# Fewer, wider matmuls in a seven-product linear layer with LoRA: products of one bank, a product accumulated onto another, and sums split over VectorE and ScalarE

## The chip, the cores and the metric

The kernel runs on one core of one Trainium2 chip. The metric is the device time of one execution in microseconds (us). Before the change it is 739.07 us, the median of three runs (739.04, 739.07 and 739.59). One execution was also taken by the hardware profiler: it took 739.53 us, of which 737.7 us lie between its first and its last instruction (the span).

## The reference

The input `x` has 128 sequences of 64 rows and 1024 columns, in float32. Each sequence has an adapter number from 0 to 23. With `A` (1024 x 16) and `B` (16 x 1024) of that adapter:

```python
base_out = einsum('bti,oi->bto', x, W) + b          # W is 1024 x 1024
lora_h   = einsum('bti,bir->btr', x, A)
lora_out = einsum('btr,bro->bto', lora_h, Bm)
out      = x + base_out + lora_out * 2.0
```

## The kernel before, in words

**Tiles and pairs.** Two sequences make a tile of 128 rows, and two tiles make a pair. There are 32 pairs, and the main loop does one pair in each of its passes, here called windows (`window(p, b)`). The first two and the last two windows are written out, the others are a loop. Windows do not begin and end together on the engines: each engine has its own instruction stream, and semaphores alone order one against another.

**Seven products.** The two tiles' rows, the two halves of the input columns and the two halves of the output columns form a 2 x 2 block product, which is done in Strassen's way (Winograd's form) with seven half-size products in place of eight. They run on TensorE in this order: `A11_B11` (P1), `S1_T1` (P5), `A12_B21` (P2), `A22_T4`, `S2_T2`, `S4_B22`, `S3_T3`. The four output blocks are C11 = P1 + P2, C12 = P1 + P5 + `S2_T2` + `S4_B22`, C21 = P1 + `S2_T2` + `S3_T3` + `A22_T4`, C22 = P1 + `S2_T2` + `S3_T3` + P5. The kernel lets TensorE do some of these additions: `S2_T2` accumulates onto P1's banks, `S3_T3` onto the same, `S4_B22` onto P5's.

**Each product.** An operand in float32 is split in a high part (float32r, `x_hi`, `TA_hi`, `TB_hi`) and the rest (`x_lo`, `W_lo`), and high x high, high x low and low x high are summed. A product has four contraction steps (`KH`), and `step` issues six matmuls for each, two of 256 columns for every one of the three terms (L672, L676, L679), so 24 to a product. Every matmul loads its own 128 x 128 weights. The products of `A11_B11`, `S1_T1`, `A12_B21` and `A22_T4` also carry the columns of LoRA's `A`: their second matmul of a term has 320 or 288 columns instead of 256. The other three (right operand in `TB_hi`) have no such columns.

**LoRA's second half.** The columns of `A` give `lora_h` in pieces; ScalarE copies them to `h_parts` (`copy_h`, L401), VectorE adds and transposes them in `h_split` (L515 to L529) into `hT`, and `lora` (L708) multiplies `hT` with `B_split`, two matmuls of 256 for each output block. Three blocks are done in the middle of `S4_B22` (`lora_rest`), the fourth (`lora_22`) after the next window's `A11_B11`.

**PSUM.** The eight banks are four slots of two banks; a product fills 256 columns of both banks of a slot (and LoRA's columns behind those of the second). Slots X and Y change places between even and odd windows, Z and V do not.

**Taking results out.** ScalarE copies P1, P5, U2 (P1 + `S2_T2`) and U3 (U2 + `S3_T3`) to `held` (`copy_out`, L395), and VectorE adds each of them to a slot (`sum_out`, L537), once for every output block, into `out_sb`. GpSimd then adds `x` to `out_sb` by an accumulating DMA (L318) and stores it (L320), one tile after the other.

**Other work in a window.** VectorE transposes the next pair's x blocks (`turn_x`, L471), forms Strassen's sums of them (`sum_x`, L480), the low parts (`x_low`, L486; `A_low`, L500; `B_low`, L507) and the difference of the A's (L492). ScalarE makes the high parts (`x_high`, L374; `A_high`; `B_high`, L388, twice a window). The sync engine's queue loads x blocks, A and B.

**Order.** It is written out by hand, one list to an engine. In `window`, TensorE waits before each product for what frees its slot, and in `operands_of` for its operands. VectorE's list is: C21's sum, `x_low(S3_T3)`, C22's sum, `turn_x`, `B_low`, `sum_x`, A's difference, `h_split`, four `x_low`, `A_low`, `x_low(S2_T2)`, C11's sum, `x_low(S4_B22)`, C12's sum. The last window has lists of its own (`last_window`, `last_product` with L759). Ahead of the windows stands the preparation of W: transposes by TensorE (`turn_W`, L768) and subtractions by matmuls of 512 columns with a negative identity as weights (`take_off`, L778), then `W_high` and `W_low` (L626).

## Time and profile before

| what | value |
|---|---|
| median of three runs | 739.07 us |
| profiled execution | 739.53 us |
| its span | 737.7 us |
| mean granted TensorE clock | 0.996 |
| TensorE matmul busy | 720.6 us (98%), 5792 instructions |
| VectorE busy | 583.6 us (79%), 971 instructions |
| ScalarE busy | 372.7 us (51%), 624 instructions |
| GpSimd busy | 107.9 us (15%), 148 instructions |
| DMA engines busy | q0 39.4%, q1 39.1% of 16 engines' span |

How to read it: the page gives for each engine the time in which it had an instruction running; matmuls overlap, so the busy time of TensorE says that it is never empty, not how fast it goes. For that the starts of successive matmuls are read from the timeline. The chain that ended last is followed from the last instruction back to what released each step. In the rows below PE is TensorE, PEld its weight loads, DVE VectorE, ACT ScalarE, POOL GpSimd, and L672 is line 672 of the kernel.

### The profile page before, as it was taken

How to read it: one execution, taken by the hardware profiler on the slowest of the kernel's cores; microseconds unless marked ns; L12 is line 12 of the kernel's file. 1: busy time of each engine (PE TensorE's matmuls, PEld its weight loads, DVE VectorE, ACT ScalarE, POOL GpSimd, SP SyncE). 2: the span in 40 equal slices, each digit the busy share in tenths (PEclk: the TensorE clock that was granted, in tenths of full speed). 3: DMA queues.
4: the chain of work that ended last, by engine and by line, in shares of the span. 5: the costliest groups of instructions: out<-in, count | busy, mean ns of one | idle time of the engine just before them, and what ended most of it. 6: DMA issues, size and time to landing. Idle time of an engine off the chain costs nothing.

```text
span 737.7 us, 18701 instructions
## 1 busy us (share of the span) xinstructions
PE 720.6 (98%) x5792; PEld 718.0 (97%) x5792; DVE 583.6 (79%) x971; ACT 372.7 (51%) x624; POOL 107.9 (15%) x148
## 2 busy tenths in 40 slices
PE   6699999999999999999999999999999999999997
PEld 6689999999999999999999999999999999999997
DVE  1798778877877887787788788788778778877874
ACT  3575444555544555554455555445555444555541
POOL 1611101111110111111011111011111101111110
PEclk9999999999999999999999999999999999999999
DMA  9335788997778898788889878878977787996754
GB/s 284 87 77 118 144 183 175 188 186 151 163 165 164 172 189 172 156 164 160 169 183 185 159 163 171 160 165 191 185 150 171 164 160 170 194 180 145 166 152 128
DMA packets 227817, 121.92 MB, mean 165 GB/s; under 512 B 206931, under 2 KB 207444, under 8 KB 227798
## 3 DMA queue, kind: packets, MB, share of 16 engines
q0 software_dynamic: 18000, 65.54, 39.4%
q1 hardware_dynamic: 209794, 56.13, 39.1%
q8 instruction: 10, 0.16, 0.1%
q14 instruction: 9, 0.07, 0.0%
q10 hardware_dynamic: 4, 0.01, 0.0%
HBM read 88.09 MB, written 33.55 MB: 165 GB/s over the span
## 4 chain that ended last, share of the span: by engine, by line
PE 96%; DVE 1%; DMA 1%; ACT 1%; POOL 0%; issue 0%; POOLq 0%
PE acc L672 31%; PE acc L679 30%; PE acc L676 29%; PE acc L708 4%; PE acc L768 2%; DMA W_lands<-in_L_cond_W 1%; DVE W_lo L626 1%; PE acc L778 1%; PE acc L759 0%; POOL x_sum L347 0%; DVE x_turned L471 0%; ACT TA_hi L433 0%; DVE TA_hi L500 0%; ACT x_hi L374 0%; ACT TB_hi L433 0%
## 5 line engine op out<-in xcount | busy, mean ns | idle before, releaser
L676 PE MATMUL acc<-W_lo,x_hi 128*128 128x256 f32 x1784 | 356.8, 282 | 0.0
L676 PEld LDWEIGHTS acc<-W_lo,x_hi 128*128 128x128 f32 x1784 | 295.4, 195 | 0.0
L672 PE MATMUL acc<-TA_hi,x_hi 128*128 128x256 f32 (+1 forms) x1024 | 219.7, 295 | 0.8 <-DVE W_lo L626 0.8
L679 PE MATMUL acc<-TA_hi,x_lo 128*128 128x256 f32 (+1 forms) x1024 | 213.2, 288 | 0.0
L395 ACT COPY held<-acc 128x512 f32<-128x512 f32 x127 | 74.6, 587 | 204.1 <-PE acc L679 204.1
L672 PEld LDWEIGHTS acc<-TA_hi,x_hi 128*128 128x128 f32 x1024 | 167.5, 195 | 1.2 <-DVE W_lo L626 1.2
L679 PEld LDWEIGHTS acc<-TA_hi,x_lo 128*128 128x128 f32 x1024 | 160.9, 196 | 0.0
L537 DVE TENSOR_TENSOR out_sb<-acc,held 128x512 f32<-128x512 f32 x126 | 86.8, 689 | 83.8 <-PE acc L708 43.9
L679 PE MATMUL acc<-TB_hi,x_lo 128*128 128x256 f32 x760 | 153.0, 283 | 0.0
L672 PE MATMUL acc<-TB_hi,x_hi 128*128 128x256 f32 x760 | 152.9, 282 | 0.0
L388 ACT ACTIVATE B_split<-B_raw 32x2048 fp32r<-32x2048 f32 x64 | 122.6, 1916 | 0.8
L672 PEld LDWEIGHTS acc<-TB_hi,x_hi 128*128 128x128 f32 x760 | 120.2, 195 | 0.0
L679 PEld LDWEIGHTS acc<-TB_hi,x_lo 128*128 128x128 f32 x760 | 119.7, 195 | 0.0
L374 ACT ACTIVATE x_hi<-x_sum 128x512 fp32r<-128x512 f32 x96 | 60.2, 628 | 78.8 <-PE acc L679 75.9
L318 POOL DMA_DIRECT2D out_sb<-in_x x62 | 55.6, 897 | 237.9 <-DVE out_sb L537 237.0
L320 POOL DMA_DIRECT2D out<-out_sb x62 | 34.2, 552 | 357.1 <-DMA out_sb<-in_x 350.9
L486 DVE TENSOR_TENSOR x_lo<-x_turned,x_hi 128x512 fp32r<-128x512 f32 x125 | 83.2, 686 | 1.0
L374 ACT ACTIVATE x_hi<-x_turned 128x512 fp32r<-128x512 f32 x128 | 81.1, 634 | 3.2 <-DVE x_turned L471 2.4
L471 DVE STREAM_TRANSPOSE x_turned<-x_blk 128x1024 f32<-128x1024 f32 x64 | 75.6, 1220 | 0.1
L507 DVE TENSOR_TENSOR B_split<-B_raw,B_split 32x2048 fp32r<-32x2048 f32 x32 | 73.0, 2281 | 2.6 <-ACT B_split L388 1.6
L486 DVE TENSOR_TENSOR x_lo<-x_sum,x_hi 128x512 fp32r<-128x512 f32 x93 | 63.6, 684 | 0.0
L401 ACT COPY h_parts<-acc 128x64 f32<-128x64 f32 x128 | 27.0, 211 | 52.1 <-PE acc L679 52.1
(64 smaller groups left out, 439.1 us busy)
## 6 DMA issues: line engine op xcount, KB each, us to landing
x_blk<-in_x SPq DMA_DIRECT2D x256, 128.0 KB, 6.0
out<-out_sb POOLq DMA_DIRECT2D x63, 512.0 KB, 4.0
out_sb<-in_x POOLq DMA_DIRECT2D x62, 512.0 KB, 6.1
A_raw<-in_L_cond_lora_As SPq DMA_DIRECT2D x128, 64.0 KB, 3.8
B_raw<-in_L_cond_lora_Bs SPq DMA_DIRECT2D x128, 64.0 KB, 2.1
W_lands<-in_L_cond_W SPq DMA_DIRECT2D x2, 1024.0 KB, 6.3
out_sb<-in_L_cond_W SPq DMA_DIRECT2D x1, 1024.0 KB, 5.5
held<-in_L_cond_W SPq DMA_DIRECT2D x1, 1024.0 KB, 7.9
```

The source lines that it names most:

```text
L318: pool.dma_start(out_sb[:, n], tile_of(x_tiles, p, n), accum_op=ALU.add).then_inc(added[n], 16)
L320: pool.dma_start(tile_of(out_tiles, p, n), out_sb[:, n]).then_inc(stored[n], 16)
L374: nc.scalar.activation(x_hi[:, i], x_source(i), ACT.Copy).then_inc(x_hi_done, 1)
L388: nc.scalar.activation(B_split[where:where + Q], B_raw[0:Q], ACT.Copy).then_inc(B_hi_done, 1)
L395: return nc.scalar.copy(held[:, HELD_OF[what]].rearrange("p (h o) -> p h o", h=2), slot(at)[:, :, 0:OQ])
L471: nc.vector.transpose(x_turned[:, n].rearrange("p u (r b) e -> p (u r) e b", r=NQ), x_blk[:, n].rearrange("p u r (a e) -> p (u r) e a", e= ...
L486: nc.vector.tensor_tensor(x_lo[:, i], x_source(i), x_hi[:, i].bitcast(F32), ALU.subtract).then_inc(x_lo_done, 1)
L507: nc.vector.tensor_tensor(B_split[Q:2 * Q], B_raw[0:Q], B_split[0:Q].bitcast(F32), ALU.subtract).then_inc(B_lo_done, 1)
L537: nc.vector.tensor_tensor(out_sb[:, n, first:first + OH].rearrange("p (h o) -> p h o", h=2), slot(at)[:, :, 0:OQ], held[:, HELD_OF[what]]. ...
L672: pe.matmul(acc[:, 2 * at + n, 0:OQ + n * h_columns], left(x_hi, i, kt), columns(i, kt, n, h_columns), start=first and kt == 0, stop=False ...
L676: pe.matmul(acc[:, 2 * at + n, 0:OQ], left(x_hi, i, kt), W_lo[:, i, kt, OQ * n:OQ * (n + 1)], start=False, stop=False, skip_group_check=no ...
L679: last = pe.matmul(acc[:, 2 * at + n, 0:OQ + n * h_columns // 2], left(x_lo, i, kt), columns(i, kt, n, h_columns // 2), start=False, stop= ...
```

## The change

Four things change together.

1. **One bank for products without LoRA's columns.** `S2_T2`, `S3_T3` and `S4_B22` go to one bank each, `S2_T2` and `S3_T3` to the same (`X_BANK`), `S4_B22` to `S_BANK`, in three matmuls of 512 columns to a contraction step instead of six of 256. LoRA's blocks for these banks (C12, C22) are one matmul of 512 instead of two of 256. In the last window `S2_T2` and `S3_T3` keep matmuls of 256, in the banks `Z_BANK`.
2. **P2 accumulates onto P1's banks** (`A_BANK`), LoRA's columns too, once ScalarE has copied P1 out. C11 is then whole in PSUM when LoRA's block is added, and ScalarE copies it to `out_sb` (`copy_c11`). One of the four `copy_h` falls away.
3. **The sums.** ScalarE now copies P1 alone. VectorE forms G = P1 + P5 (`sum_g`), C12 as `S2_T2`'s bank + G (`part_12`) and then + `S4_B22`'s bank in place in `out_sb` (`sum_12`), C21 as X bank + P1 (`part_21`) and then + `A22_T4`'s banks in place (`sum_21`), C22 as X bank + G (`sum_22`). These are six VectorE sums of 512 columns to a window in place of four, and two ScalarE copies of 512 in place of four.
4. **The order.** On VectorE `turn_x` comes before C22's sum, `sum_g` follows `B_low`, two of the four `x_low` come before `h_split` and two after it, `part_12` follows `h_split`. TensorE's waits follow the new users of the banks. The preparation has one more memset (a part of `h_parts`).

The diff, cut to its core:

```diff
-P1_OUT, P5_OUT, Y_H_OUT, V_H_OUT, U2_OUT, U3_OUT = range(6)
-COPIES = 6
+P1_OUT, P5_H_OUT, Y_H_OUT, V_H_OUT = range(4)
+COPIES = 4
+G_SUM, C12_PART, C12_SUM, C21_PART, C21_SUM, C22_SUM = range(6)
+SUMS = 6
...
+        A_BANK, Z_BANK, V_BANK, X_BANK, S_BANK = 0, 2, 4, 6, 7
+        BANK_OF = {A11_B11: A_BANK, A12_B21: A_BANK, S1_T1: Z_BANK, A22_T4: V_BANK,
+                   S2_T2: X_BANK, S3_T3: X_BANK, S4_B22: S_BANK}
...
             def add_x_and_store(p, n):
-                pool.wait_ge(out_done, p * 4 + 2 * n + 2)
+                if n == 0:
+                    pool.wait_ge(c11_done, p + 1)
+                pool.wait_ge(sum_done, p * SUMS + [C12_SUM, C22_SUM][n] + 1)
...
+                (h_parts[:, 0, 1], 0.0),
...
             def window(p, b):                                   # ScalarE
-                if exists(p - 1):
-                    u3_out(p - 1, 1 - b)
                 x_high(S3_T3, p)
-                copy_out(p, P1_OUT, A11_B11, X_OF[b], C11)
-                copy_h(p, A11_B11, X_OF[b], 0, 0).then_inc(copied, 1)
+                copy_p1(p)
                 B_high(p, 0)
-                copy_out(p, P5_OUT, S1_T1, Z, C22)
-                copy_h(p, S1_T1, Z, 1, 0).then_inc(copied, 1)
+                copy_h(p, S1_T1, 1, 0)
+                if exists(p + 1):
+                    x_high(A11_B11, p + 1)
                 B_high(p, 2 * Q)
...
-                copy_out(p, U2_OUT, S2_T2, X_OF[b], C12).then_inc(copied, 1)
+                    x_high(S2_T2, p + 1)
+                if not is_last(p):
+                    copy_c11(p)
...
             def window(p, b):                                   # VectorE
                 if exists(p - 1):
-                    sum_21(p - 1, 1 - b)
+                    part_21(p - 1)
+                    sum_21(p - 1)
                 x_low(S3_T3, p)
+                turn_x(p + 1)
                 if exists(p - 1):
-                    sum_22(p - 1, 1 - b)
-                if exists(p + 1):
-                    turn_x(p + 1)
+                    sum_22(p - 1)
                 B_low(p)
-                if exists(p + 1):
-                    sum_x(p + 1)
-                    A_difference(p + 1)
+                sum_g(p)
+                sum_x(p + 1)
+                A_difference(p + 1)
+                x_low(A11_B11, p + 1)
+                x_low(S1_T1, p + 1)
                 h_split(p)
-                if exists(p + 1):
-                    for i in (A11_B11, S1_T1, A12_B21, A22_T4):
-                        x_low(i, p + 1)
-                    A_low(p + 1)
-                    x_low(S2_T2, p + 1)
-                sum_11(p, b)
-                if exists(p + 1):
-                    x_low(S4_B22, p + 1)
-                sum_12(p, b)
+                part_12(p)
+                x_low(A12_B21, p + 1)
+                x_low(A22_T4, p + 1)
+                A_low(p + 1)
+                x_low(S2_T2, p + 1)
+                sum_12(p)
+                x_low(S4_B22, p + 1)
...
+            def step(i, p, kt):
+                at = BANK_OF[i]
+                if i in TB_OF and not (is_last(p) and at == X_BANK):
+                    start = kt == 0 and i != S3_T3
+                    pe.matmul(acc[:, at], left(x_hi, i, kt), TB_hi[:, TB_OF[i], kt], start=start, stop=False,
+                              skip_group_check=True)
+                    pe.matmul(acc[:, at], left(x_hi, i, kt), W_lo[:, i, kt], start=False, stop=False,
+                              skip_group_check=True)
+                    return pe.matmul(acc[:, at], left(x_lo, i, kt), TB_hi[:, TB_OF[i], kt], start=False,
+                                     stop=kt == KH - 1, skip_group_check=True)
...
             def lora(p, n, half, at, start=False):
+                if at in (X_BANK, S_BANK):
+                    last = pe.matmul(acc[:, at], hT[:, n], B_split[:, n, OH * half:OH * (half + 1)],
+                                     start=False, stop=True, skip_group_check=True)
...
             def window(p, b):                                   # TensorE
                 if reused(p):
-                    pe.wait_ge(out_done, (p - 1) * 4 + C11 + 1)
-                product(A11_B11, p, b)
+                    pe.wait_ge(c11_done, p)
+                product(A11_B11, p)
                 if reused(p):
-                    lora_22(p - 1, 1 - b)
-                    pe.wait_ge(out_done, (p - 1) * 4 + C12 + 1)
-                product(S1_T1, p, b)
-                if reused(p):
-                    pe.wait_ge(out_done, (p - 1) * 4 + C22 + 1)
-                product(A12_B21, p, b)
-                product(A22_T4, p, b)
+                    pe.wait_ge(sum_done, (p - 1) * SUMS + C21_PART + 1)
+                    lora(p - 1, 1, 1, X_BANK)
+                product(S1_T1, p)
                 pe.wait_ge(copied, p * COPIES + P1_OUT + 1)
-                product(S2_T2, p, b)
-                pe.wait_ge(copied, p * COPIES + P5_OUT + 1)
+                product(A12_B21, p)
+                if reused(p):
+                    pe.wait_ge(sum_done, (p - 1) * SUMS + C21_SUM + 1)
+                product(A22_T4, p)
+                if reused(p):
+                    pe.wait_ge(sum_done, (p - 1) * SUMS + C22_SUM + 1)
+                if is_last(p):
+                    pe.wait_ge(sum_done, LAST * SUMS + G_SUM + 1)
+                product(S2_T2, p)
...
-                product(S4_B22, p, b, lora_rest)
+                product(S4_B22, p, lora_rest)
...
-                pe.wait_ge(copied, p * COPIES + U2_OUT + 1)
+                pe.wait_ge(sum_done, p * SUMS + C12_PART + 1)
...
```

## Rows read from the trace of the kernel before

**Rows 1.** The page: busy time of each engine, share of the span, instructions.
```profile
PE 720.6 (98%) x5792; PEld 718.0 (97%) x5792; DVE 583.6 (79%) x971; ACT 372.7 (51%) x624; POOL 107.9 (15%) x148
```

**Rows 2.** The page: the chain that ended last, shares of the span by engine.
```profile
PE 96%; DVE 1%; DMA 1%; ACT 1%; POOL 0%; issue 0%; POOLq 0%
```

**Rows 3.** The chain in order of time: first and last of 32 groups. Start, length.
```profile
57.13 0.72 PE acc L708 x6
...
728.38 0.72 PE acc L708 x6
```

**Rows 4.** Timeline of PE, a window's `S2_T2` and `S4_B22`. Start, length, instructions.
```profile
399.82 0.40 PE L672 MATMUL acc<-TB_hi,x_hi 128*128 128x256 f32 x2
...
403.18 0.40 PE L679 MATMUL acc<-TB_hi,x_lo 128*128 128x256 f32 x2
403.42 0.88 PE L708 MATMUL acc<-B_split,hT 128*128 128x256 f32 x6
```

**Rows 5.** Timeline of PE, W's preparation, matmuls of 512 columns.
```profile
33.84 0.40 PE L778 MATMUL acc<-W_lo,minus_ident 128*128 128x512 f32 x1
...
36.15 0.39 PE L778 MATMUL acc<-W_lo,minus_ident 128*128 128x512 f32 x1
...
37.82 0.39 PE L778 MATMUL acc<-W_lo,minus_ident 128*128 128x512 f32 x1
...
39.20 0.39 PE L778 MATMUL acc<-W_lo,minus_ident 128*128 128x512 f32 x1
```

**Rows 6.** Timeline of PE, start of a window: a 256 and a 320 wide matmul.
```profile
408.45 0.43 PE L672 MATMUL acc<-TA_hi,x_hi 128*128 128x256 f32 x2
...
408.72 0.40 PE L676 MATMUL acc<-W_lo,x_hi 128*128 128x256 f32 x2
```

**Rows 7.** Timeline of DVE in the window before that start; [idle before <- releaser].
```profile
390.42 0.69 DVE L537 TENSOR_TENSOR out_sb<-acc,held 128x512 f32<-128x512 f32 x1 [1.33 <-PE acc L708]
...
393.42 2.28 DVE L507 TENSOR_TENSOR B_split<-B_raw,B_split 32x2048 fp32r<-32x2048 f32 x1
395.74 0.69 DVE L480 TENSOR_TENSOR x_sum<-x_turned 128x512 f32<-128x512 f32 x1
...
398.40 0.28 DVE L492 TENSOR_TENSOR A_raw<-A_raw 128x128 f32<-128x128 f32 x1
399.55 0.80 DVE L515 TENSOR_REDUCE h_rows<-h_parts 64x32 f32<-64x128 f32 x2 [0.87 <-ACT h_parts L401]
...
402.08 0.42 DVE L529 SCALAR_TENSOR_TENSOR hT<-h_turned,hT 32x256 fp32r<-32x256 f32 x1
402.53 0.69 DVE L486 TENSOR_TENSOR x_lo<-x_turned,x_hi 128x512 fp32r<-128x512 f32 x1
403.14 0.69 DVE L486 TENSOR_TENSOR x_lo<-x_sum,x_hi 128x512 fp32r<-128x512 f32 x1
```

**Rows 8.** Timeline of ACT in the same window.
```profile
390.10 0.59 ACT L395 COPY held<-acc 128x512 f32<-128x512 f32 x1 [1.89 <-PE acc L679]
...
390.68 1.92 ACT L388 ACTIVATE B_split<-B_raw 32x2048 fp32r<-32x2048 f32 x1
...
399.31 0.21 ACT L401 COPY h_parts<-acc 128x64 f32<-128x64 f32 x1 [1.58 <-PE acc L679]
```

**Rows 9.** Timeline of POOL: x added to a tile, then its store.
```profile
408.41 0.87 POOL L318 DMA_DIRECT2D out_sb<-in_x  x1 [7.72 <-DVE out_sb L537]
414.36 0.55 POOL L320 DMA_DIRECT2D out<-out_sb  x1 [5.08 <-DMA out_sb<-in_x]
```

**Rows 10.** Timeline of DVE and PE in the first window.
```profile
53.10 0.81 DVE L515 TENSOR_REDUCE h_rows<-h_parts 64x32 f32<-64x128 f32 x2 [0.97 <-ACT h_parts L401]
...
56.97 0.88 PE L708 MATMUL acc<-B_split,hT 128*128 128x256 f32 x6
```

**Rows 11.** Timeline of POOL and PE at the start: last memset, first matmuls.
```profile
4.63 0.09 POOL L338 MEMSET B_raw<- 32x1 f32 x1
...
6.00 1.83 PE L768 MATMUL acc<-ident,W_lands 128*128 128x128 f32 x7 [6.00 <-DMA W_lands<-in_L_cond_W]
```

More of the change, by code:

```diff
@@ L28 @@
 S1, S3, S2, S4 = range(4)
-P1_OUT, P5_OUT, Y_H_OUT, V_H_OUT, U2_OUT, U3_OUT = range(6)
-COPIES = 6
+P1_OUT, P5_H_OUT, Y_H_OUT, V_H_OUT = range(4)
+COPIES = 4
+G_SUM, C12_PART, C12_SUM, C21_PART, C21_SUM, C22_SUM = range(6)
+SUMS = 6
 L11, L12, L21, L22 = range(4)
-C11, C12, C21, C22 = range(4)
 def cond_resid_lora(nc, x, slot_of_batch, W, bias, lora_As, lora_Bs, out):
@@ L665, in left @@
                 return part[:, i, kt // E, :, kt % E]
-            def step(i, b, kt):
-                at = slot_of(i, b)
-                first = i in (A11_B11, S1_T1, A12_B21, A22_T4)
-                h_columns = 2 * RR if first else 0
+            def step(i, p, kt):
[8 more added lines that the diff above has]
+                                     stop=kt == KH - 1, skip_group_check=True)
+                if at == X_BANK:
+                    at = Z_BANK
+                h_columns = 2 * RR if i in TA_OF else 0
+                start = kt == 0 and i not in (A12_B21, S3_T3)
@@ L678, in step @@
                 for n in range(2):
-                    last = pe.matmul(acc[:, 2 * at + n, 0:OQ + n * h_columns // 2], left(x_lo, i, kt),
+                    last = pe.matmul(acc[:, at + n, 0:OQ + n * h_columns // 2], left(x_lo, i, kt),
                                      columns(i, kt, n, h_columns // 2), start=False, stop=kt == KH - 1,
-                                     skip_group_check=not first)
+                                     skip_group_check=True)
                 return last
-            SPLIT = {A11_B11: AT[S3_T3, 0], S1_T1: AT[A22_T4, 0], A12_B21: AT[S3_T3, 1], A22_T4: AT[A22_T4, 1]}
+            SPLIT = {A11_B11: AT[S3_T3, 0], S1_T1: AT[S3_T3, 1], A22_T4: AT[A22_T4, 1]}
@@ L758, in last_product @@
                                               (x_lo, columns(S3_T3, kt, n, 0))):
[L759 removed]
+                            last = pe.matmul(acc[:, Z_BANK + n, 0:OQ], left(x_part, S3_T3, kt), right,
                                              start=False, stop=kt == KH - 1, skip_group_check=True)
```

210 lines of the change are left out of this document (114 added, 96 removed).

## The prediction, made before the change was run

> **What bounds the kernel now.** I read first the busy times of the page [rows 1]: TensorE (PE) has matmuls running in 98% of the span, VectorE in 79%, ScalarE in 51%. The chain that ended last [rows 2] says the same from the other side: 96% of it is TensorE. Then the chain in order of time [rows 3]: the group of six LoRA matmuls comes once a window, 32 times, at 57.13 first and 728.38 last, which makes (728.38 - 57.13) / 31 = 21.653 us a window. What ends the kernel is thus the sum of the distances between successive matmul starts. A change counts if it shortens these or if it puts a wait before TensorE where none is now. What VectorE and ScalarE gain or lose counts only through such a wait.
>
> **Part 1: fewer, wider matmuls.** A product in `TB_hi` has 4 steps x 6 matmuls of 256 columns; it gets 4 x 3 of 512. So every two matmuls become one, with the same columns. How many: the windows 0 to 30 have three such products, 31 x 3 x 12 = 1116 merged pairs; the last has `S4_B22` alone, 12. LoRA's block for C12 merges one pair in each of 32 windows, that for C22 in 31. Sum 1116 + 12 + 32 + 31 = 1191 pairs, so 4601 matmuls in place of 5792.
>
> The price of two of 256: from 399.82 to 403.18 [rows 4] there lie 14 twos, 3.36 us, so 0.240 us for two, 120 ns each. LoRA's six in 0.72 us [rows 3] have the same 120 ns. The price of one of 512: W's preparation has them, each with its own weight load, and often two in a row into one bank, as the changed products will [rows 5]. From 33.84 to 36.15 there are ten distances, 2.31 us, from 37.82 to 39.20 six, 1.38 us: 16 distances in 3.69 us, 231 ns each. A merged pair saves 240 - 231 = 9 ns, and 1191 x 9 ns = 10.7 us. In a full window it is 3 x 12 + 2 = 38 pairs, 0.34 us: the window goes from 21.65 to 21.31.
>
> The bounds of this term. Upwards: as printed, no one of the 16 distances is below 0.23 us, which with rounding is 225 ns, a saving of 15 ns or 17.9 us. Downwards: in a product with LoRA's columns a matmul of 256 and one of 320 take 408.72 - 408.45 = 0.27 us [rows 6], 0.03 more than two of 256; by that 64 columns cost 30 ns, 256 cost 120, and one of 512 costs 240: no saving. That it costs more than 240 I exclude, since none of the 16 does. I take 231, because rows 5 show the very shape that is added, while rows 6 stand on one hundredth of a microsecond. A page of the Trainium skill speaks against the size of this: "TensorE: Matmul & The Clock Gate", section "Back-to-back issue gap", gives N/2.4 + 2.5 ns from one start to the next at full clock. By it only 2.5 ns would go with each merged pair, 1191 x 2.5 ns = 3.0 us, an estimate from that page; it also gives 109 and 216 ns for the two widths where the rows have 120 and 231, so the trace shows a larger fixed part than the page.
>
> **Part 2: waits that TensorE could get.** The tight one is `hT`, which LoRA's blocks need in the middle of `S4_B22`. I set a window's start to 0; the window of rows 7 began at 408.45 - 21.65 = 386.80. TensorE asks for `hT` at 403.42 - 386.80 = 16.62 now [rows 4], and 18 merged pairs (12 of `S2_T2`, 6 of the first half of `S4_B22`) earlier after the change, 16.62 - 0.16 = 16.46. Now `hT` is ready at 402.08 + 0.42, that is 15.70, and VectorE had been idle 0.87 us before `h_split`, waiting for ScalarE's last copy of h [rows 7].
>
> After the change VectorE has this list. The idle 1.33 us before C22's sum [rows 7] goes, since `turn_x` fills it, so its work up to `B_low` ends early (C21's two sums and `x_low` at 0.61 to 0.72 each, `turn_x` and C22's sum 393.42 - 390.42 = 3.00, together 5.1 from about 0.3 on, when `S3_T3` is out: until 5.4). `B_low` still waits for ScalarE's first `B_high`, which ended at 390.68 + 1.92 = 392.60, that is 5.80 [rows 8]; `copy_p1` stands ahead of it as P1's copy did (390.10), and a copy of h fewer, so I keep 5.80. Then, from the starts in rows 7: `B_low` 395.74 - 393.42 = 2.32; `sum_g` 0.61 (a step of 512 columns, 403.14 - 402.53); `sum_x` 398.40 - 395.74 = 2.66; A's difference 0.28 + 0.03; two `x_low` 1.22. That is 5.80 + 2.32 + 0.61 + 2.66 + 0.31 + 1.22 = 12.92. The last copy of h ends at 399.31 + 0.21, 12.72 [rows 8], so now VectorE is late, by 0.2, and no longer ScalarE. `h_split` takes 402.50 - 399.55 = 2.95: `hT` at 15.87, 0.59 before TensorE asks for it. The addition of 1.83 us ahead of `h_split` is hidden by the 0.87 of idle time and by a margin that was 0.92. If that cover is gone, each further tenth costs 31 x 0.1 = 3.1 us.
>
> In the first window the same sum starts from `h_split` at 53.10 with 0.97 idle before it [rows 10]: 53.10 - 0.97 + 1.83 + 2.95 = 56.91, and TensorE asks at 56.97 - 0.16 = 56.81. That is 0.1 us lost, once.
>
> The other waits are far off. After `h_split` come `part_12` (15.9 to 16.6), four `x_low` and `A_low`, and C12's sum near 19, after `S4_B22`; eight instructions of at most 0.7 us with one wait inside, so VectorE ends its list before 20.5, some 0.8 us before the window does. `part_12` must be done before `S3_T3` starts, at 16.46 + 0.72 + 6 x 0.231, about 18.5: margin 1.9. It is placed earlier than C12's sum was, and it needs the store of the pair before. GpSimd starts the chain of that store by x's addition when C12's sum ends, now about 1.7 us earlier than at 408.41; the store is issued 5.95 us later [rows 9], at about 4.3, and if it takes as long again to land it is down at 10.2: margin over 5. If it were not, `part_12` would hold up on VectorE the `x_low` of `A12_B21`, `A22_T4` and `S2_T2`, `A_low` and C12's sum, and TensorE would wait before `S3_T3`. C21's and C22's sums, which free V and X, end by 5.4; TensorE asks at 9.3 and 12.3. C11's copy by ScalarE follows LoRA's block at 17 and ends by 18; TensorE asks at 21.3. P2 waits for P1's copy, done at 390.10 + 0.59, 3.9; TensorE asks at 6.3. `turn_x` 1.9 us earlier lets the sync engine's queue load the next x blocks earlier by the same, and B and A behind them; these loads keep their distance to GpSimd's addition, which also moves forward.
>
> VectorE gains two sums of 0.69 a window, some 43 us of busy time in all, and goes to about 626; ScalarE loses two copies of 0.59 and one of 0.21 or 0.22, also some 43 us. Both cost nothing so long as the waits above hold. The added memset (under 0.3 us) delays the last one of 4.63 us, and the first matmul waits for W until 6.00 [rows 11]: hidden. In the last window `S2_T2` and `S3_T3` keep 256 columns and VectorE's adds of x come before `h_split`, where it idles; the end after `S4_B22` keeps its order, 0.
>
> **Sum.** The profiled execution took 739.53 us (span 737.7 and 1.8 around it): 739.53 - 10.7 + 0.1 = 728.9. The median of the runs is 0.46 below the profiled one, so 728.5 us.
>
> **The rivals.**
> A. The forecast, a merged pair saves 4 to 13 ns, 4.8 to 15.5 us: 739.07 + 0.1 less these, 723.7 to 734.4. For it: the 16 distances. Against it: these stand in the preparation, while other engines do other work than in the windows.
> B. Most of a matmul's price grows with its columns, and what is fixed is small, as rows 6 have it: 0 to 4 ns a pair, 734.4 to 739.2. Against it stand rows 5, for which 512 columns would have to cost 240. The page's rule named above would lie here, at 736.1 by its figure.
> C. `hT` becomes the bound (the other side). VectorE's list from `B_low` to `h_split` has no idle time left, so anything late in it reaches TensorE at the middle of `S4_B22`. From 0.59 us of delay TensorE waits; from 0.59 + 0.34 = 0.93 us a window is longer than before. At twice my margin, 1.18 us, a window loses 0.59 and gains 0.34: 31 x 0.25 = 7.8, 746.8 us. For it: the margin is the smallest of all. Against it: if all three added instructions took their whole 0.69 us, with 0.03 between, that is only 0.33 more.
> D. 512 columns in the windows stream better than in the preparation, over 13 ns a pair: 719 to 724. Against it: no one of the 16 does that.
>
> **How the numbers follow.** A 0.80, B 0.10, C 0.06, D 0.04. The time is A's, 728.5. The range 724.5 to 735.0 leaves out a little of A at its low end, D, C, and the greater part of B: under 2 in 10. About 0.2%, 1.5 us, is what a measurement of this kernel can tell from no change. Faster: A, D and the part of B below 737.6, 0.80 + 0.04 + 0.07 = 0.91. Same: the rest of B and a C that just cancels, 0.04. Slower: 0.05.
>
> **What would show it.** In the trace of the changed kernel: 4601 matmuls; starts of the 512-wide ones 0.23 us apart in the windows; groups of LoRA's matmuls 21.31 us apart, five in the middle of `S4_B22` and one after `A11_B11`; no idle time of TensorE there; `hT` done some 0.6 us before the group in `S4_B22`; VectorE near 626 us. Distances of 0.24 would prove B. A gap of TensorE in the middle of `S4_B22` that ends with VectorE would prove C. The forecast is wrong above all if the distance of 512-wide matmuls between other engines' work is not that of the preparation.

## The result, and the profile after

The changed kernel takes 736.00 us, the median of 8 runs (732.69 to 736.43), against 739.23 for the kernel before, timed beside it. The ratio is 0.9949, with an interval of 0.9937 to 0.9962: faster by 3.2 us. The forecast was 728.5 with a range of 724.5 to 735.0, so seven tenths of the forecast gain did not come, and the time lies 1.0 us above the range. The profiled execution took 735.96 us, with a span of 734.1.

The page of the changed kernel, busy times and the chain by engine, against [rows 1] and [rows 2]:

```profile
PE 716.7 (98%) x4601; PEld 667.2 (91%) x4601; DVE 626.8 (85%) x1035; ACT 342.8 (47%) x528; POOL 107.2 (15%) x149
...
PE 96%; DVE 1%; DMA 1%; ACT 1%; POOL 0%; issue 0%; POOLq 0%
```

The 4601 matmuls are the forecast count and VectorE's 626.8 us what the prediction worked out. ScalarE's busy time fell by 29.9 us to 342.8, where the prediction had some 43 (the durations of its instructions add up to 44.7 us less, 363.5 for 408.2; the page counts the time in which two overlap once). TensorE did not wait for it, and TensorE is still 96% of the chain. So the bound is the one that was read, and the loss is to be looked for in the distances between matmul starts.

The timeline of TensorE in the changed kernel, one window from its `S2_T2` on (start, length, instructions):

```profile
397.20 0.40 PE L712 MATMUL acc<-TB_hi,x_hi 128*128 128x512 f32 x1
...
400.03 0.40 PE L712 MATMUL acc<-TB_hi,x_hi 128*128 128x512 f32 x1
...
401.44 0.40 PE L764 MATMUL acc<-B_split,hT 128*128 128x256 f32 x2
...
403.54 0.39 PE L712 MATMUL acc<-TB_hi,x_hi 128*128 128x512 f32 x1
...
406.34 0.43 PE L724 MATMUL acc<-TA_hi,x_hi 128*128 128x256 f32 x2
...
409.60 0.43 PE L724 MATMUL acc<-TA_hi,x_hi 128*128 128x256 f32 x2
...
412.63 0.43 PE L724 MATMUL acc<-TA_hi,x_hi 128*128 128x256 f32 x2
...
415.67 0.43 PE L724 MATMUL acc<-TA_hi,x_hi 128*128 128x256 f32 x2
...
427.85 0.43 PE L724 MATMUL acc<-TA_hi,x_hi 128*128 128x256 f32 x2
```

These are the first starts of products, and at 401.44 that of LoRA's blocks in the middle of `S4_B22`. From 397.20 to 400.03 `S2_T2` runs 12 matmuls of 512: 2.83 / 12 = 236 ns each. `S3_T3` from 403.54 to 406.34 has 2.80 / 12 = 233 ns. The forecast had 231. And `A12_B21` (from 412.63), which has the same 24 matmuls as before, takes 415.67 - 412.63 = 3.04 us. The timeline of TensorE in the kernel before, `A12_B21` of a window in the middle, and `A22_T4` of the very first window:

```profile
49.61 0.43 PE L672 MATMUL acc<-TA_hi,x_hi 128*128 128x256 f32 x2
...
52.65 0.40 PE L672 MATMUL acc<-TB_hi,x_hi 128*128 128x256 f32 x2
...
414.74 0.43 PE L672 MATMUL acc<-TA_hi,x_hi 128*128 128x256 f32 x2
...
417.75 0.43 PE L672 MATMUL acc<-TA_hi,x_hi 128*128 128x256 f32 x2
```

In the middle it took 417.75 - 414.74 = 3.01 us; only the first window, at 52.65 - 49.61, had 3.04. Here is a loss that no step of the prediction has: products whose matmuls the change leaves as they were became longer, `A12_B21` and `A22_T4` by 27 ns each, `A11_B11` and `S1_T1` by 13 and 14, which makes 81 ns a window.

Added up over the profiled executions, from first starts of products in both traces, the span went from 737.7 to 734.1, by 3.6 us:

| what | before, us | after, us | difference |
|---|---|---|---|
| `S2_T2`, `S4_B22`, `S3_T3` | 273.28 | 267.09 | -6.19 |
| LoRA's blocks | 30.44 | 29.77 | -0.67 |
| the four products with LoRA's columns | 386.26 | 388.76 | +2.50 |
| first matmul of the windows | 40.39 | 40.66 | +0.27 |
| last matmul's start to the end of the span | 4.35 | 4.88 | +0.53 |

(`S3_T3` of the last window, which is not merged, takes 3.0 us in both and is left out.) The merged pairs gave 6.86 us, that is 5.8 ns for each of the 1191 and not 9. The other products gave 2.50 of it back, the two ends 0.80.

The waits that the prediction feared did not come. The timeline of VectorE in the changed kernel, in the window that begins at 406.34 - 21.51 = 384.83, against [rows 7]:

```profile
397.65 0.81 DVE L533 TENSOR_REDUCE h_rows<-h_parts 64x32 f32<-64x128 f32 x2
...
400.19 0.42 DVE L547 SCALAR_TENSOR_TENSOR hT<-h_turned,hT 32x256 fp32r<-32x256 f32 x1
```

`h_split` starts 12.82 us into the window (forecast 12.92), `hT` is done at 400.61, or 15.78 (15.87), and TensorE asks for it at 401.44, or 16.61 (16.46): a margin of 0.83 us, where 0.59 was forecast.

### The profile page after: what moved, and what is told of

Its sections match the earlier page's. It is cut to its first block, busy times and chain, and to the rows that moved or that the text cites. A ratio compares the mean times of both kernels' runs of the same rounds, so it can differ in the third digit from the quotient of the medians.

```text
span 734.1 us, 16156 instructions
## 1 busy us (share of the span) xinstructions
PE 716.7 (98%) x4601; PEld 667.2 (91%) x4601; DVE 626.8 (85%) x1035; ACT 342.8 (47%) x528; POOL 107.2 (15%) x149
## 4 chain that ended last, share of the span: by engine, by line
PE 96%; DVE 1%; DMA 1%; ACT 1%; POOL 0%; issue 0%; POOLq 0%
PE acc L724 19%; PE acc L730 18%; PE acc L727 17%; PE acc L716 12%; PE acc L714 12%; PE acc L712 12%; PE acc L764 2%; PE acc L759 2%; PE acc L822 2%; DMA W_lands<-in_L_cond_W 1%; DVE W_lo L666 1%; PE acc L832 1%; PE acc L813 0%; DVE x_turned L489 0%; POOL x_sum L358 0%; ACT TA_hi L451 0%
## 5 line engine op out<-in xcount | busy, mean ns | idle before, releaser
L727 PE MATMUL acc<-W_lo,x_hi 128*128 128x256 f32 x1032 | 207.3, 282 | 0.0
L727 PEld LDWEIGHTS acc<-W_lo,x_hi 128*128 128x128 f32 x1032 | 177.7, 196 | 0.0
L724 PEld LDWEIGHTS acc<-TA_hi,x_hi 128*128 128x128 f32 x1024 | 171.2, 195 | 4.8 <-DVE W_lo L666 1.2
L716 PE MATMUL acc<-TB_hi,x_lo 128*128 128x512 f32 x376 | 149.2, 397 | 0.0
L714 PE MATMUL acc<-W_lo,x_hi 128*128 128x512 f32 x376 | 149.0, 396 | 0.0
L712 PE MATMUL acc<-TB_hi,x_hi 128*128 128x512 f32 x376 | 148.7, 396 | 0.0
L716 PEld LDWEIGHTS acc<-TB_hi,x_lo 128*128 128x128 f32 x376 | 73.6, 196 | 14.3
L714 PEld LDWEIGHTS acc<-W_lo,x_hi 128*128 128x128 f32 x376 | 73.3, 195 | 12.8
L712 PEld LDWEIGHTS acc<-TB_hi,x_hi 128*128 128x128 f32 x376 | 73.3, 195 | 11.9
L415 ACT COPY h_parts<-acc 128x64 f32<-128x64 f32 x96 | 19.8, 206 | 89.8 <-PE acc L730 89.8
```

Of the source, the lines that this page charges most:

```text
L712: pe.matmul(acc[:, at], left(x_hi, i, kt), TB_hi[:, TB_OF[i], kt], start=start, stop=False, skip_group_check=True)
L714: pe.matmul(acc[:, at], left(x_hi, i, kt), W_lo[:, i, kt], start=False, stop=False, skip_group_check=True)
L716: return pe.matmul(acc[:, at], left(x_lo, i, kt), TB_hi[:, TB_OF[i], kt], start=False, stop=kt == KH - 1, skip_group_check=True)
L724: pe.matmul(acc[:, at + n, 0:OQ + n * h_columns], left(x_hi, i, kt), columns(i, kt, n, h_columns), start=start, stop=False, skip_group_che ...
L727: pe.matmul(acc[:, at + n, 0:OQ], left(x_hi, i, kt), W_lo[:, i, kt, OQ * n:OQ * (n + 1)], start=False, stop=False, skip_group_check=True)
```

## The experiments

The theory after the traces: (1) a matmul of 512 costs more in the windows than in W's preparation, and (2) the untouched products run at a second pace. Its rivals: both come from other engines' traffic, which the change has raised (VectorE from 79% to 85%); or some other part of the change (P2's accumulation, the sums, the order) costs it.

### TensorE by itself

`alone_after` and `alone_before` keep TensorE's stream of the kernel after and of the kernel before and take everything else out of the windows but what the first window needs. Neither gives a result. The edit of `alone_after`, cut to its core:

```diff
 def operands_of(i, p):
+    if not (isinstance(p, int) and p == 0):
+        return
...
 def window(p, b):                                   # TensorE
-    if reused(p):
-        pe.wait_ge(c11_done, p)
     product(A11_B11, p)
...
-windows(dve, window)
+window_0()          # x_low(S3_T3, 0), B_low(0), h_split(0)
```

> This kernel keeps TensorE's stream of the changed kernel for all 32 windows, without its waits; the other engines do the preparation and the first window's operands and then nothing until TensorE is done, so the output holds no result. The last window has matmuls of 512 too. In the changed kernel's trace a product with LoRA's columns takes 3.03 to 3.04 us (3.013 to 3.021 before) and the 512-wide matmuls start 233 to 236 ns apart (231 in W's preparation). Theory L (load: the other engines' and DMAs' traffic stretches the matmuls): from window 1 on, LoRA products at 3.013 us or less, 512-wide at 231 ns or less. Theory E (entry: TensorE's own sequence of widths sets the pace, whatever the other engines do): 3.03 to 3.04 us and 233 to 236 ns, as in the full kernel.

> The same with TensorE's stream of the kernel before: matmuls of 256 throughout, no waits after the first window, other engines idle, no result in the output. Theory E: LoRA products at 3.013 to 3.021 us and TB products at 2.87 to 2.88, as in the full kernel before, so 27 ns a product less than in the other kernel of this pair. Theory L: the LoRA products of both kernels of the pair take the same time, at 3.013 us or less.

The stores follow after the last product, so the whole times (822.22 and 829.88 us, one run each) say nothing; the distances do. The windows view of `alone_after` (stretch, length, then busy time of PE, PEld, DVE, ACT, POOL, granted clock, DMA share, GB/s), and its PE timeline in `S3_T3`:

```profile
100.00:400.00 300.00, 300.00 (x1933) 279.12 (x1933) 0.00 (x0) 0.00 (x0) 0.00 (x0) 1.00 0.00 0
```

```profile
421.91 0.40 PE L626 MATMUL acc<-TB_hi,x_hi 128*128 128x512 f32 x1
...
424.03 0.40 PE L626 MATMUL acc<-TB_hi,x_hi 128*128 128x512 f32 x1
```

No other engine has an instruction and no DMA moves a byte, there as well as at 421.91, and nine distances still take 424.03 - 421.91 = 2.12 us, 236 ns each. So the price of the 512-wide matmul is TensorE's own. `alone_before` agrees with the kernel before to the ns: a window of 21.653 us in both. The other engines cost TensorE nothing before. But in `alone_after` the LoRA products ran at 3.013 to 3.030 us, not at 3.030 to 3.040, and its window is 21.433 us where the changed kernel has 21.513. So the same matmuls alone keep the better pace, with 512-wide ones among them, and it stays open here what the other engines have to do with the second one.

### The width alone

`narrow_all` is the changed kernel with all its sums, accumulations and order, but with matmuls of 256 again. `narrow_s3_end` has them only in the last step of `S3_T3`, just before the next window's `A11_B11`.

```diff
+if i in TB_OF and not (is_last(p) and at == X_BANK) and (COND):
+    for part, right in ((x_hi, TB_hi), (x_hi, W_lo), (x_lo, TB_hi)):    # six matmuls, the two halves of one bank
+        for n in range(2):
+            last = pe.matmul(acc[:, at, half], left(part, i, kt), right[..., half], ...)
+    return last
# narrow_all: COND = True, and LoRA's blocks too; narrow_s3_end: i == S3_T3 and kt == KH - 1
```

> The changed kernel with its first part alone undone: S2_T2, S3_T3, S4_B22 and LoRA's blocks for C12 and C22 are two matmuls of 256 again, in the two halves of their one bank; P2's accumulation, the sums and the order stay changed. Theory E: the LoRA products return to 3.013 to 3.021 us, a window is 21.65 us, the time is that of the kernel before, 739.2 plus or minus 0.7. Theory L: they stay at 3.03 to 3.04 us with VectorE at 85%, a window is 21.73, the time 741.7.

> The changed kernel, but the last contraction step of S3_T3 is six matmuls of 256 in place of three of 512, so that A11_B11 is entered from matmuls of 256 as it was before the change. Theory E: A11_B11 returns to 3.017 us, perhaps the three LoRA products behind it too; the step itself costs 0.02 us a window, so the time is between the same as the changed kernel and 1.9 us below it. Theory L: no LoRA product changes and the time is 0.6 us above the changed kernel's 736.0.

`narrow_all` took 739.80 us, ratio 1.0010 (1.0000 to 1.0019), and its window is 21.653 us, that of the kernel before. So P2's accumulation, the six sums and the order together are worth nothing or a loss of some 0.4 us (in its trace the end is 0.7 us longer than before, the windows are not). And the LoRA products run at 3.013 to 3.021, as before, with VectorE as busy as after the change (85% of the span): in a stream of 256-wide matmuls the other engines' load alone does not make the second pace.

`narrow_s3_end` merges 93 pairs fewer (three in each of 31 windows), and still has the shorter window, 21.447 us against 21.513: 734.18 us, 0.9930 (0.9913 to 0.9947), some 1.8 us less. Its LoRA products take 3.040 us in the first window and about 3.018 in all others. A short run of 256-wide matmuls ahead of them brings the pace back, though all other matmuls of these three products are 512 wide.

### How long a pace lasts

`narrow_first` does `S3_T3` in matmuls of 256 in the first window alone (`COND` is `isinstance(p, int) and p == 0 and i == S3_T3`). `first_l12` does so too, and does LoRA's C12 in two of 256 in every window.

```diff
-if at in (X_BANK, S_BANK):
+if at == S_BANK:                      # first_l12: C12 in two matmuls of 256
+    for q in range(2): ...
+elif at in (X_BANK, S_BANK):
```

> The changed kernel, but S3_T3 of the first window alone is 24 matmuls of 256; all other windows are as changed. So far, LoRA products that began a run at the slow pace (3.040 us in the first window) went to 3.013 once a run of 256-wide matmuls had passed, and in the changed kernel, which has none after W's preparation, stayed slow in all 32 windows. Theory M (TensorE's pace is a state that its stream keeps until a run of 256-wide matmuls resets it): one reset lasts, windows of 21.433 us as in alone_after, 31 x 0.08 = 2.5 us under the changed kernel's 736.0, about 733.5. Theory R (a reset is needed in every window, as narrow_s3_end has it): from window 2 or 3 on 21.513 us, time 736.

> narrow_first with LoRA's block for C12 in two matmuls of 256, so that six of 256 stand in the middle of S4_B22. In the fast pace S4_B22's second half and S3_T3 took 1.415 and 2.827 us, behind five LoRA matmuls of which one is 512 wide; in the slow pace 1.397 and 2.800. Theory M extended (what stands just ahead sets the distance of the 512-wide ones): they come near 232 ns a matmul (S2_T2 in the fast pace), 1.39 and 2.79, a window of about 21.39 to 21.40 us, 1 us under narrow_first. Rival: no such effect, the two of 256 cost 7 ns a window more, 0.2 us above narrow_first.

`narrow_first` took 733.19 us, 0.9918 (0.9904 to 0.9931): 2.8 us less than the changed kernel, by one product of the first window done otherwise. In its trace the first window runs at 3.013 even before that product. Its PE timeline in the middle, `A12_B21`:

```profile
411.04 0.43 PE L736 MATMUL acc<-TA_hi,x_hi 128*128 128x256 f32 x2
...
414.05 0.43 PE L736 MATMUL acc<-TA_hi,x_hi 128*128 128x256 f32 x2
```

414.05 - 411.04 = 3.01 us, some 17 windows after the edit. The pace keeps itself, for 31 windows, with the very instructions that ran at 3.04 in the changed kernel and with the other engines at work; the window is 21.433 us, that of `alone_after`. So the other engines' load does not set the pace from window to window. `first_l12` missed its expectation: 735.59 us, 0.9947 (0.9933 to 0.9960). Its pace was 3.04 in the first window, 3.01 in the second, behind the `S3_T3` of 256, and 3.04 from the third on. So the good pace can also be lost again, and the two matmuls of 256 in the middle of `S4_B22` are enough for it.

`after_again` is the changed kernel unchanged, to see whether its pace is the same each time.

> The changed kernel unaltered, a control on this chip. Of its eight runs one had a span of 730.9 us, the others 733.5 to 734.6. If the pace is a state picked by chance before or in the first window, its spans fall again in two groups 2.5 to 3 us apart, and the profiled run has LoRA products either at 3.040 us (window 21.513) or at 3.013 (window 21.433) throughout. If the slow pace belongs to the change itself, all runs lie at 733.5 to 734.6.

735.75 us, 0.9948 (0.9935 to 0.9962), window 21.513 us again. Its first window ran at 3.01 and all later ones at 3.04, the other way round than in the kernel before.

The traces show where that first window parts from the one of `alone_after`. The timelines of TensorE in the middle of the first `S4_B22`, `after_again` and then `alone_after`:

```profile
56.66 0.40 PE L716 MATMUL acc<-TB_hi,x_lo 128*128 128x512 f32 x1
56.98 0.50 PE L764 MATMUL acc<-B_split,hT 128*128 128x256 f32 x2
57.33 0.40 PE L759 MATMUL acc<-B_split,hT 128*128 128x512 f32 x1
```

```profile
56.61 0.40 PE L630 MATMUL acc<-TB_hi,x_lo 128*128 128x512 f32 x1
56.84 0.40 PE L678 MATMUL acc<-B_split,hT 128*128 128x256 f32 x2
57.08 0.39 PE L673 MATMUL acc<-B_split,hT 128*128 128x512 f32 x1
```

From `S1_T1` up to there the products take the same times in both. Then `after_again` stops at LoRA's blocks, for `hT`, 0.2 us in all (0.32 and 0.35 us where `alone_after` has 0.23 and 0.24). Behind the stop `S3_T3` takes 2.800 us and the next window has the second pace; without it `S3_T3` takes 2.827 and the pace stays good. `narrow_first` has the same stop, `S3_T3` in 256, and keeps the good pace. So the stop of the first window, the one that the prediction priced at 0.1 us, may be what tips the stream. No run takes it alone out of the whole kernel, and it isn't the only way in: in the first trace of the changed kernel the second pace was there before the stop, and `first_l12` fell into it without one. Of the 13 runs of this kernel one took 732.69 us, and the other twelve 735.33 to 736.43. 736.0 - 2.5 for the better pace would be 733.5, so the one run fits a stream that fell into it; it has no trace, and this stays a guess.

### What the 512-wide matmul waits for

In W's preparation the weights are `minus_ident`, 128 elements side by side. In the products they are `part[:, i, kt // E, :, kt % E]` (`left`), every second element of a row. `ident_weights` puts `minus_ident` in the place of x's weights in the three wide products; `row_weights` takes 128 elements of x side by side, other weights for each matmul.

```diff
-pe.matmul(acc[:, at], left(x_hi, i, kt), TB_hi[:, TB_OF[i], kt], ...)
+pe.matmul(acc[:, at], minus_ident[:, :], TB_hi[:, TB_OF[i], kt], ...)      # ident_weights
+pe.matmul(acc[:, at], whole(x_hi, i, kt), TB_hi[:, TB_OF[i], kt], ...)     # row_weights
+# whole: part[:, i, kt // E, (P // E) * (kt % E):(P // E) * (kt % E + 1)], flattened
```

> The changed kernel with minus_ident, 128 columns in a row, as the weights of all 512-wide matmuls of S2_T2, S3_T3 and S4_B22 (so these products are wrong): the shape of W's preparation, where the distances go from 224 to 236 ns in its runs of eight and, in two traces, settle at 226 to 227. Theory W (x's weights, read with a step of two, cost the 512-wide matmuls more than minus_ident's): distances of 226 to 231 ns, S3_T3 at 2.72 to 2.77 us. Theory P (only the state of the stream counts, the preparation's runs were too short to show it): 232 to 236 ns, S3_T3 at 2.79 to 2.83, as in the traces so far.

> The changed kernel with the 512-wide matmuls' weights taken as 128 neighbouring columns of x_hi and x_lo instead of every second one (the contraction then mixes even and odd columns, so these products are wrong). Nothing else changes: as many weight loads, different data in each. Theory W: as with minus_ident, 226 to 231 ns. Rival, that it is the reuse of the same weights and not the step: 232 to 236 here and 226 to 231 with minus_ident. Theory P: 232 to 236 in both.

729.84 and 729.76 us, one run each, and the same window to the ns, 21.327 us. The PE timeline of `row_weights` in `S3_T3`:

```profile
421.96 0.39 PE L715 MATMUL acc<-TB_hi,x_hi 128*128 128x512 f32 x1
...
424.00 0.43 PE L727 MATMUL acc<-TA_hi,x_hi 128*128 128x256 f32 x2
```

Nine distances in 424.00 - 421.96 = 2.04 us, 227 ns each. Since the same weights again and again give the same as other weights each time, reuse is not it; what is left is the step of two elements. It shows in the groups by line, weight loads alone (count | busy us, mean ns of one | idle before), of the kernel before, the changed kernel and `row_weights` in turn (of the loads of `minus_ident`, the group in which all ran at a granted clock of 1.00, the level of 2.4 GHz; the two others hold two each at 0.50, 1.2 GHz, and their medians are 188 too):

```profile
L778 PEld LDWEIGHTS acc<-TB_hi,minus_ident 128*128 128x128 f32 x4 | 0.8, 188 | 0.2
```

```profile
L712 PEld LDWEIGHTS acc<-TB_hi,x_hi 128*128 128x128 f32 x376 | 73.3, 195 | 11.9
```

```profile
L715 PEld LDWEIGHTS acc<-TB_hi,x_hi 128*128 128x128 f32 x376 | 70.6, 188 | 12.6
```

A load of neighbouring weights takes 188 ns, one of every second element 195, and a matmul of 512 behind it comes every 227 ns or every 233 to 236. The Trainium skill, "Advanced Engine Details and Errata", section "SBUF Cachelines", has lines of 16 bytes and wants at least two hits on a line for full speed. A step of two float32 has two hits on each line, so by that rule it would be free. These rows differ for the weight load, and the measurement decides.

### Neighbouring weights in the kernel itself

`rows_after` and `rows_before` store x's high and low parts so that the weights lie side by side, in the changed kernel and in the kernel before. Here ScalarE reads neighbours and writes with a step of 128, and VectorE writes with it and reads `x_hi` with it.

```diff
-x_hi = sb("x_hi", [P, PRODUCTS, UH, P, E], F32R)
+x_hi = sb("x_hi", [P, PRODUCTS, UH, E, P], F32R)                            # x_lo too
-nc.scalar.activation(x_hi[:, i], x_source(i), ACT.Copy)
+nc.scalar.activation(x_hi[:, i].rearrange("p u e r -> p u r e"), x_source(i), ACT.Copy)    # x_low too
-return part[:, i, kt // E, :, kt % E]
+return part[:, i, kt // E, kt % E]
```

> The changed kernel with x_hi and x_lo stored so that the 128 weights of every matmul are neighbours (even and odd columns apart); ScalarE, VectorE and, for the first pair, GpSimd write them with a step, all else and the result are the same. Theory W, for all matmuls: 512-wide at 227 ns as in row_weights, and 256-wide at about 115 as LoRA's with hT as weights, 115 to 120: LoRA products from 3.04 down to about 2.92, a window of 20.85 us, the time about 715 to 718. Rival W512 (only the 512-wide ones gain): a window of 21.2 to 21.33, 727 to 730. Rival: the strided writes slow ScalarE and VectorE so far that hT is late and TensorE idles in S4_B22: over 730.

> The same layout in the kernel before: all its matmuls are 256, 288 or 320 wide. Theory W for all: 115 to 117 ns, products of S2, S4, S3 at 2.76 to 2.81 (2.88 now), a window of 20.9 to 21.2 us, 716 to 725; a merged pair would then save 230 - 227 = 3 ns instead of 6. Rival W512: 256-wide stay at 120 and the time at 739.

In both the theory's time was missed, by the slow writes that the last rival of `rows_after` names. `rows_after` took 751.74 us, 1.0155 (1.0141 to 1.0169). Its groups of ScalarE and VectorE that write the parts, and its waits of TensorE's weight loads (us in all, times, longest):

```profile
L389 ACT ACTIVATE x_hi<-x_turned 128x512 fp32r<-128x512 f32 x128 | 148.9, 1166 | 50.3 <-PE acc L719 47.7 <-DVE x_turned L492 2.4 <-issue 0.2
...
L507 DVE TENSOR_TENSOR x_lo<-x_turned,x_hi 128x512 fp32r<-128x512 f32 x125 | 135.8, 1126 | 0.0
```

```profile
PEld acc L767 <- DVE hT L550: 28.3, 31, 1.7
```

ScalarE's instructions grew from 634 to 1166 ns and VectorE's from 683 to 1126, VectorE came to 93% of the span, and `hT` became the bound: TensorE stops for it in 31 windows, 28.3 us in all. That is rival C of the prediction, made by hand. `S3_T3`, which no wait touches, ran at 2.72 us, 227 ns a matmul, and all LoRA products at 3.01. `rows_before` took 761.95 us, 1.0300 (1.0284 to 1.0316), where TensorE stops for VectorE's sums. Its weight loads fell to 189 to 192 ns, and its matmuls of 256 still came every 120 ns. Faster loads help the wide ones alone.

So the step has to go into the reads. `rows_wide` does that for the three wide products, `rows_wide_first` adds the edit of `narrow_first` to it, `rows_all` does it for all seven:

```diff
+def rowed(part, i):                   # the same memory, seen as [p, u, e, r]
+    return part[:, i].rearrange("p u r e -> p (u r e)").rearrange("p (u e r) -> p u e r", u=UH, e=E)
-nc.scalar.activation(x_hi[:, i], x_source(i), ACT.Copy)
+nc.scalar.activation(rowed(x_hi, i), x_source(i).rearrange("p u r e -> p u e r"), ACT.Copy)    # x_low too
-return part[:, i, kt // E, :, kt % E]
+return rowed(part, i)[:, kt // E, kt % E]
# rows_wide: for i in TB_OF alone; rows_all: for every i
```

> The changed kernel with x_hi and x_lo of S2_T2, S4_B22 and S3_T3 alone stored with neighbouring weights, and written in that order from sources read with a step of two (rows_after wrote with a step, at 1.13 to 1.17 us an instruction in place of 0.63 to 0.69). Theory W: 512-wide matmuls at 227 ns, S2, S4 and S3 together 8.23 us and not 8.43, LoRA products at 3.013 or 3.040; a window of 21.2 to 21.33 us, the time 727 to 730. Rival: stepped reads are as slow as stepped writes, three instructions on ScalarE and three on VectorE a window at some 1.15 us; VectorE's added 1.4 us stand behind h_split but for one x_low, so hT comes at most 0.5 us later, inside its margin, and the time is still 727 to 731. Theory P (the state alone): 736.

> The same with the first window's S3_T3 in matmuls of 256, the reset of narrow_first. Theory M: LoRA products at 3.013 in all later windows, a window of 21.21 to 21.24 us and the time near 726.5 to 728. If the pace settles by the new sequence whatever the first window did: the same window as rows_wide.

> rows_wide with neighbouring weights for all seven products (reads with a step of two, as in rows_wide, which cost 0.64 to 0.69 us an instruction, no more than before). Theory W2 (the weights' step also decides the LoRA products' pace): 3.013 us in all windows as in rows_after, a window of about 21.22 us and the time near 726.5. Rival (the stop for hT had reset it there): 3.030 to 3.043, a window of 21.33 and the time of rows_wide, 729.8.

| kernel | us | ratio (interval) | LoRA product, us | `S2_T2` / `S4_B22` / `S3_T3`, us | window, us |
|---|---|---|---|---|---|
| before | 739.23 | | 3.016 | 2.873 / 2.878 / 2.880 | 21.653 |
| after | 736.00 | 0.9949 (0.9937 to 0.9962) | 3.036 | 2.828 / 2.806 / 2.800 | 21.513 |
| `narrow_first` | 733.19 | 0.9918 (0.9904 to 0.9931) | 3.018 | 2.785 / 2.814 / 2.827 | 21.433 |
| `rows_wide` | 729.78 | 0.9866 (0.9850 to 0.9883) | 3.037 | 2.770 / 2.749 / 2.723 | 21.327 |
| `rows_wide_first` | 730.42 | 0.9877 (0.9860 to 0.9893) | 3.037 | 2.770 / 2.749 / 2.723 | 21.327 |
| `rows_all` | 726.00 | 0.9817 (0.9803 to 0.9830) | 3.013 | 2.735 / 2.749 / 2.720 | 21.193 |

(The LoRA product is the mean of the four; all are medians over the windows. Each ratio is to the kernel before timed beside that kernel.) `rows_wide` gives the width what the forecast hoped for and has the 3.04 pace from the second window on. In `rows_wide_first` the 3.01 pace lasted one window more, so that the edit gained nothing there and its expectation was missed. In `rows_all` all weights of x lie side by side, and after its very first product the pace is 3.01 in all 32 windows. The page of `rows_all`, the groups that write the parts, and its PE timeline from `A12_B21` over `A22_T4` and `S2_T2`:

```profile
PE 706.6 (98%) x4601; PEld 655.6 (90%) x4601; DVE 623.9 (86%) x1035; ACT 351.4 (48%) x528; POOL 107.6 (15%) x149
```

```profile
L395 ACT ACTIVATE x_hi<-x_turned 128x512 fp32r<-128x512 f32 x128 | 86.0, 672 | 66.1 <-PE acc L727 63.5 <-DVE x_turned L498 2.4 <-issue 0.2
L513 DVE TENSOR_TENSOR x_lo<-x_turned,x_hi 128x512 fp32r<-128x512 f32 x125 | 82.8, 683 | 0.0
```

```profile
407.38 0.43 PE L735 MATMUL acc<-TA_hi,x_hi 128*128 128x256 f32 x2
...
413.40 0.39 PE L723 MATMUL acc<-TB_hi,x_hi 128*128 128x512 f32 x1
...
416.14 0.39 PE L723 MATMUL acc<-TB_hi,x_hi 128*128 128x512 f32 x1
```

The two LoRA products take 413.40 - 407.38 = 6.02 us, `S2_T2` 2.74. Reads with a step of two cost VectorE nothing (683 ns for 683) and ScalarE 38 ns of 634; for VectorE's reads this trace agrees with the section of the Trainium skill named above, ScalarE's took 6% longer. `rows_all` leaves no work out and beats both kernels: 13.6 us less than the kernel before, some 10 less than the change alone. What such reads would give the kernel before was not tried.

## Why the prediction was wrong

**The bound and the counts were right.** TensorE bounds both kernels, 1191 pairs were merged, VectorE grew by what was worked out, `hT` came 0.09 us earlier than said, and no TensorE wait arose in the windows after the first. "The end after `S4_B22` keeps its order, 0" was 0.53 us off: in the whole kernels with the changed order 4.7 to 5.2 us lie between the last matmul's start and the end of the span, 4.35 before. At the end the sync engine waits for TensorE's sequencer, before and after, and 0.5 us longer after:

```profile
SPq L70 <- PEq L70: 0.6, 1, 0.6
```

```profile
SPq L73 <- PEq L73: 1.1, 1, 1.1
```

Why that grew was not tried. `rows_before`, which has the order of the kernel before, has an end of 5.4 us, so that it is not shown that the change did it. The stall in the first window was 0.06 us in the profiled execution and 0.2 in that of `after_again`, forecast 0.1.

**The step that failed first: "231 ns each", from W's preparation.** The term 240 - 231 = 9 ns a pair was mis-sized; it measured 5.8. [Rows 5] show 512 columns with their own weight load, but with `minus_ident` as weights, which lie side by side. The products' weights lie two apart, and that costs 6 to 9 ns of each 512-wide matmul (227 against 233 to 236). The shape in the row's text, 128*128 128x512, is the same for both; the step shows in the duration of the weight loads, 188 against 195 ns, which the prediction did not read. Nor was 231 the settled price of the preparation's own matmuls. The PE timeline of `narrow_all`, which has the same preparation, from the second of its matmuls:

```profile
33.43 0.40 PE L850 MATMUL acc<-W_lo,minus_ident 128*128 128x512 f32 x1
...
34.12 0.39 PE L850 MATMUL acc<-TA_hi,minus_ident 128*128 128x512 f32 x1
...
35.71 0.39 PE L850 MATMUL acc<-W_lo,minus_ident 128*128 128x512 f32 x1
```

The first three distances take 0.69 us, 230 ns each, the next seven 1.59 us, 227 ns each, the price of neighbouring weights in the products. In the trace of before the short run had not come to rest, and its mean of 231 was neither of the two prices. The closing sentence named the right danger, a distance that is not that of the preparation, but the argument put down against it was other engines' work. `alone_after` shows that this was not it.

**The step that was missing: untouched products.** The four products with LoRA's columns were counted at nothing. They have two paces (`A12_B21` and `A22_T4` 3.013 and 3.040 us for the same 24 matmuls), and the changed kernel ran at the second in all its traced windows but the first one of `after_again`: 2.50 us in the sum, 2.8 us by the clock (`narrow_first` against the changed kernel). The trace of before held both paces, its first window at 3.04 and the others at 3.01, so that the question could have been seen. What the runs show: the other engines' load does not hold it (`narrow_first` ran at the better pace under it), 256-wide matmuls just ahead of `A11_B11` end it (`narrow_s3_end`, `first_l12`), the better pace can last 31 windows (`narrow_first`), and the second one showed only where these products' weights lie two apart (`rows_all` and `rows_after` have none of it after the first product). Outside the first window it showed only with 512-wide matmuls in the stream, but not in all such streams (`alone_after`). What inside TensorE keeps a pace, and what tips it from one to the other, stays open.

**The rivals.** B's range, 734.4 to 739.2, holds the time, and not by B's mechanism: the mean pair saved 5.8 ns (those of `S2_T2` 3.7, those of `S4_B22` and `S3_T3` 6.0 and 6.7), and the columns' share of the price is smaller than B had it, since 512 columns settle at 227 ns in `rows_all`, 13 less than two of 256. The rule of the Trainium skill that the prediction weighed ("TensorE: Matmul & The Clock Gate", section "Back-to-back issue gap") gave 736.1, 0.1 from the time measured; but the sum by it has one part, 2.5 ns a pair, where the runs have two, 5.8 ns a pair and 2.5 us given back. By that formula the two widths take 109 and 216 ns; the settled distances were 120 and 227. The section gives the formula for a single matmul by itself, and for a sustained stream of loads and matmuls some 131 ns at 512 columns, from which these 227 lie far. A time that agrees does not show the reason. C did not come, nor did D: even with other weights, in `rows_all`, a pair saves 13 ns at the settled distance and some 12 in the mean of the three products, and the time is 726.0. (The bound of 225 ns for the 16 distances was drawn from rounded starts; in the trace's finer ones the least is 224.)

**The range.** Its upper end, 735.0, rested on a term whose two bounds came from other shapes (rows 5 and rows 6), and on nothing for what the change leaves alone. With 0 to 9 ns a pair, which both rows allow, it would have had to reach 739.

## What to carry to other kernels

A price taken from another stage of the same trace holds only where the operands lie alike in memory: compare the durations of the weight loads too, and take the distance at the end of a run, not its mean. Where wide matmuls are the bound, lay the weights side by side, and let ScalarE and VectorE read with the small step rather than write with the large one. After a change of the matmul stream look at the products that were not changed as well: their pace can move by 1%.

## What the runs showed of the hardware

- A weight load of 128 x 128 with a step of two float32 takes 195 ns against 188, and the 512-wide matmuls behind it come every 233 to 236 ns against 227; matmuls of 256 come every 120 ns with either (`rows_before`).
- The same 24 matmuls of 256 to 320 columns (`A12_B21`, `A22_T4`) have two paces, 3.013 and 3.040 us, that keep themselves from window to window; the granted clock of a window is 1.00 at either (384.83 to 406.34 after, 386.80 to 408.45 before).
- ScalarE's writes with a step of 128 elements took 1166 ns where neighbours took 634, VectorE's instructions that write and read `x_hi` with it 1126 where neighbours took 683; reads with a step of two took 672 and 683.
